# A state-space mixer's convolution read from PSUM, silu of z from PSUM, and softplus split into plain VectorE operations

## The chip, the cores and the metric

The kernel runs on one core of one Trainium2 chip. The metric is the device time of one execution in microseconds; before the change its median over three runs is 2587.27 us (2585.74 to 2589.32). Engines are named as the profile names them: PE (TensorE), PEld (its weight loads), DVE (VectorE), ACT (ScalarE), POOL (GpSimd), SP (SyncE).

## The reference, cut to what matters

An audio tower: patch embedding, attention, a mixture of experts, then a stack of four state-space (Mamba) layers, and a second mixture of experts. There are 64 sequences of T = 23 tokens, N = 1472 tokens in all, of width 192. The change touches only the state-space layers' mixer:

```python
xz = einsum('bld,ed->ble', u, in_proj_w);  x, z = split(xz, 2)      # 384 channels each
xp = pad(x, 3 zeros ahead of each sequence)
x = sum(conv_w[:, k] * xp[:, k:k + L, :] for k in range(4)) + conv_b
x = silu(x)
dt, Bm, Cm = split(einsum(x, x_proj_w))                              # 12, 16, 16
dt = softplus(einsum(dt, dt_proj_w) + dt_proj_b)
h = exp(dt * A) * h + (dt * x) * B       # along the sequence, for 16 states
y = sum over states(h * C) + x * D_skip
y = y * silu(z)
return einsum(y, out_proj_w)
```

## The kernel before

The function `state_space` does all four layers. A layer's 1472 tokens are cut into NC = 4 chunks of CT = 368 columns (16 whole sequences of 23), so there are 16 chunks n = 0 to 15 in the whole stack. The 384 inner channels lie as DT3 = 3 blocks d of 128 partitions, so a tile "over all channels" is 128 x 1104. For each chunk there are DS = 16 states s, and each engine runs one program step per state:

- DVE, step s: `feed(s+1)` (state_in = dt_x times B, B read from a PSUM bank), then the scan of state s (hs = decay * h + state_in, two SBUF inputs), then what `start` puts in that step for the next chunk.
- POOL, step s: c_states = states times C, once scan s is done (`scanned`); after step 5 the gate of the chunk before, y times silu(z).
- ACT, step s: three decays exp(dt * A), up to four states ahead of the scans, then the copy of C out of PSUM (c_repeated), which waits for PE's `spread_c(s)`.
- PE, step s: `spread_b(s+1)`, `spread_c(s)` (which waits for the copy of C of state s-1), `reduce(s-3)` (the sum over states, which waits for POOL's c_states of s-3), then what `start` puts there.

While the 16 states of chunk n run, every engine also works on the start of chunk n+1: layer norm, projection into x and z (six parts m = 0 to 5, in turn in banks 6 and 7; m = 0 to 2 are x, 3 to 5 are z), convolution, silus, `project_x` (dt, B, C), `split_bc` (B and C in three bf16 parts, on DVE), `project_dt`, softplus. The table `AT` says in which step s each piece is issued. All queues are in order; engines wait for each other by semaphores. Chunk 0's start has no states beside it, and chunk 15's states have no start beside them: 15 chunks carry both.

Before, `store_in` (ACT) copies each part of the projection out of PSUM: x into `padded` (the tile conv_in, with three zero columns ahead of each sequence), z into zs. ACT's `first_tap` writes conv (the tile conv_sum), DVE's `convolve` adds three taps for each d from `padded`. ACT's `silus` waits for all z and all taps; then PE's `project_x`. PE may overwrite a projection bank once ACT has copied it (`in_stored`). Softplus of v is max(v, 0) + log(1 + exp(-|v|)) with a correction for the rounding of 1 + exp: ACT takes |v| and exp, DVE in step 13 forms u = 1 + e and the rounding lost, ACT takes log u, DVE in step 14 subtracts lost and adds max(v, 0) to give dt, then dt_x.

## Time and profile before

| | |
|---|---|
| median of three runs | 2587.27 us (2585.74 to 2589.32) |
| profiled execution, first to last instruction (its span) | 2585.3 us |
| DVE busy in the span | 1852.2 us, 72% |
| PE busy | 1810.3 us, 70% |
| POOL busy | 1018.9 us, 39% |
| ACT busy | 983.6 us, 38% |
| scans of the state-space layers | start from 723.6 to 2258.9 us |
| mean granted TensorE clock | 0.815 of full speed |

The profiled execution's own time is given only as its span. An instruction's duration runs from its issue on its engine to its end, so it holds the time in which it is held up by another engine at a memory port; time waiting for a semaphore is shown apart, as idle time with the engine and line that ended it. In the rows PE's fp32 matmuls are counted twice (x2 is one matmul of the program).

### The profile page before, as it was taken

The page shows a single profiled execution, that of the slowest core. Times are in us where ns is not written, and L with a number is a line of the kernel's source. Part 1 is how long each engine was busy: PE and PEld are TensorE (multiplying, and loading weights), DVE is VectorE, ACT ScalarE, POOL GpSimd, SP SyncE. Part 2 cuts the span into 40 slices and gives each one's busy share as a digit, 9 for nine tenths or more (in the row PEclk, how much of TensorE's full clock was granted, in tenths as well). Part 3 has the DMA queues.
Part 4 walks back from the last instruction along what each step waited for, and adds up shares of the span by engine and source line. Part 5 has one row for each costly group of instructions (what it writes and reads, how often), then busy time and mean ns, then how long its engine had stood idle before and what let it go on. Part 6 is the DMA issues. An engine that isn't in the chain of part 4 may idle for free. (4 is left out here: it accounts for less than half of the span.)

```text
span 2585.3 us, 23963 instructions
## 1 busy us (share of the span) xinstructions
PE 1810.3 (70%) x7388; PEld 1141.5 (44%) x7388; DVE 1852.2 (72%) x1740; ACT 983.6 (38%) x1985; POOL 1018.9 (39%) x463
## 2 busy tenths in 40 slices
PE   7988991886566766766765765766766766673993
PEld 3566771554333333433433432433333333343993
DVE  3165531111599999999999999999999999932343
ACT  0122331111354544544544544544544545321331
POOL 3122203001234554554554553554554554813003
PEclk9898965998577887887887888888888888875897
DMA  9100002231100000000000000000000000033112
GB/s 213 56 1 0 0 0 83 59 88 50 43 1 0 0 0 11 1 0 6 0 0 11 1 0 6 0 0 11 1 0 5 1 0 0 0 73 122 37 40 68
DMA packets 34635, 64.08 MB, mean 25 GB/s; under 512 B 6988, under 2 KB 28512, under 8 KB 33304
## 3 DMA queue, kind: packets, MB, share of 16 engines
q1 hardware_dynamic: 27875, 50.93, 7.4%
q0 software_dynamic: 6656, 11.91, 1.5%
q8 instruction: 48, 0.79, 0.1%
q14 instruction: 56, 0.46, 0.1%
HBM read 45.59 MB, written 17.20 MB: 24 GB/s over the span
## 5 line engine op out<-in xcount | busy, mean ns | idle before, releaser
L1797 POOL TENSOR_TENSOR c_states<-states,c_repeated 128x1104 f32<-128x1104 f32 x256 | 753.0, 2947 | 770.8 <-DVE states L1760 744.8
L1760 DVE TENSOR_TENSOR_SCAN states<-decay,state_in 128x1104 f32<-128x1104 f32 x256 | 790.6, 3089 | 1.3 <-DVE state_in L1746 1.3
L1506 PE MATMUL banks<-c_states,const_ident 128*128 128x368 f32 x1536 | 641.7, 563 | 141.2 <-DVE y L1729 83.4
L1506 PEld LDWEIGHTS banks<-c_states,const_ident 128*128 128x128 f32 x1536 | 339.6, 229 | 339.9 <-DVE y L1729 89.0
L1642 ACT ACTIVATE decay<-dt,a_neg 128x352 f32<-128x352 f32 x768 | 393.2, 576 | 85.1 <-DVE dt L1700 84.4
L1746 DVE TENSOR_TENSOR state_in<-dt_x,banks 128x1104 f32<-128x1104 f32 x256 | 329.3, 1287 | 14.6 <-PE banks L1494 11.5
L1648 ACT ACTIVATE c_repeated<-banks 128x368 f32<-128x368 f32 x256 | 119.1, 465 | 227.4 <-PE banks L1499 227.0
L1670 DVE SCALAR_TENSOR_TENSOR conv_sum<-conv_in,layer_conv,conv_sum 128x368 f32<-128x368 f32 x144 | 179.4, 1256 | 11.0 <-ACT conv_sum L1569 7.6
L1433 PE MATMUL banks<-ss_un,layer_in 96*128 96x368 f32 x384 | 141.1, 508 | 30.3 <-ACT ss_un L1550 30.3
L967 DVE TENSOR_TENSOR moe_expert_hidden<-moe_gate_silu,banks 128x460 f32<-128x460 f32 x32 | 20.3, 633 | 195.3 <-ACT moe_gate_silu L949 195.3
L1499 PE MATMUL banks<-bc_parts,const_spread 96*128 96x368 bf16 x256 | 91.3, 356 | 61.7 <-ACT c_repeated L1648 61.7
L1494 PE MATMUL banks<-bc_parts,const_spread 96*128 96x368 bf16 x256 | 90.1, 353 | 62.1 <-DVE state_in L1746 58.5
L106 PE MATMUL banks<-resid,const_mean 96*96 96x368 f32 x64 | 42.4, 815 | 123.6 <-DVE resid L1735 121.3
L923 PE MATMUL banks<-moe_slot_inputs,moe_expert_in 96*128 96x460 f32 x256 | 114.6, 607 | 18.0 <-issue 15.3
L1181 POOL DMA_INDIRECT combine_gathered<-results,moe_gather_rows x48 | 45.9, 957 | 187.0 <-PEq L1158 163.6
L1433 PEld LDWEIGHTS banks<-ss_un,layer_in 96*128 96x128 f32 x384 | 77.8, 206 | 88.1 <-issue 51.6
L1440 PE MATMUL banks<-conv_silu,layer_conv 128*44 128x368 f32 x96 | 59.6, 792 | 72.1 <-ACT conv_silu L1576 72.1
L295 PE MATMUL banks<-patches,patch_w 96*96 96x368 f32 x256 | 81.3, 481 | 17.4 <-DVE patches L270 17.4
L1078 PE MATMUL banks<-moe_slot_inputs,moe_tile_in 96*128 96x128 f32 x720 | 90.6, 285 | 1.0 <-ACT moe_slot_inputs L1095 1.0
L1078 PEld LDWEIGHTS banks<-moe_slot_inputs,moe_tile_in 96*128 96x128 f32 x720 | 89.1, 201 | 1.9 <-ACT moe_slot_inputs L1095 1.9
L978 POOL DMA_DIRECT2D results<-moe_expert_results x8 | 10.2, 1269 | 188.9 <-DVE moe_expert_results L959 188.9
L923 PEld LDWEIGHTS banks<-moe_slot_inputs,moe_expert_in 96*128 96x128 f32 x256 | 52.8, 210 | 71.8 <-issue 70.6
(251 smaller groups left out, 2558.5 us busy)
## 6 DMA issues: line engine op xcount, KB each, us to landing
signal<-in_x SPq DMA_DIRECT2D x4, 2109.4 KB, 16.9
moe_expert_in<-in_moe_in SPq DMA_DIRECT2D x8, 768.0 KB, 7.8
moe_all_in<-in_moe_in SPq DMA_DIRECT2D x1, 4608.0 KB, 24.1
moe_all_out<-in_moe_out SPq DMA_DIRECT2D x1, 4608.0 KB, 35.5
moe_expert_out<-in_moe_out SPq DMA_DIRECT2D x8, 384.0 KB, 8.9
slots<-zeros SPq DMA_DIRECT2D x1, 2880.0 KB
moe_slot_rows<-slots SPq DMA_DIRECT2D x30, 96.0 KB, 1.9
results<-moe_tile_results SPq DMA_DIRECT2D x30, 96.0 KB, 1.6
```

Source lines behind the costliest of these rows:

```text
L923: mm = pe.matmul(banks[2 * (n % 2) + part][:, 0:CAP], wi[e % 2][:, k, o:o + 128], xt[e % 2][:, k], start=(k == 0), stop=(k == 1))
L1078: mm = pe.matmul(banks[2 * u + h // FIRST][:, h % FIRST * TS:(h % FIRST + 1) * TS], wi[u][:, k, h * 128:(h + 1) * 128], xt[u][:, k], start ...
L1433: mm = pe.matmul(banks[6 + m % 2][:, 0:CT], in_w[:, k, m * 128:(m + 1) * 128], un[:, k], start=(k == 0), stop=(k == 1))
L1494: pe.matmul(banks[3 + s % 2][:, 0:CT], consts["spread"][:, s], bc[:, c % 2], start=True, stop=True).then_inc(b_spread, 1)
L1499: pe.matmul(banks[5][:, 0:CT], consts["spread"][:, DS + s], bc[:, c % 2], start=True, stop=True).then_inc(c_spread, 1)
L1506: mm = pe.matmul(banks[d][:, 0:CT], consts["ident"][:], prod[:, s % DEEP, d * CT:(d + 1) * CT], start=(s == 0), stop=(s == DS - 1))
L1642: last = act.activation(da[:, s % DEEP, d, :, 1:], dt[:, c % 2, d].rearrange("p (b t) -> p b t", t=T)[:, :, 1:], ACT.Exp, scale=a_neg[:, d ...
L1648: act.activation(cs[:, s % DEEP], banks[5][:, 0:CT], ACT.Copy).then_inc(c_stored, 1)
L1670: dve.scalar_tensor_tensor(out, padded[:, d, :, k:k + T], conv_w[:, d, k:k + 1], out, ALU.mult, ALU.add).then_inc(tapped, 1)
L1746: dve.tensor_tensor(dbx[:, s % DEEP].rearrange("p (d t) -> p d t", d=DT3), dtx[:, c % 2], banks[3 + s % 2][:, 0:CT].unsqueeze(1).broadcast ...
L1760: dve.tensor_tensor_scan(hs[:, s % DEEP], da[:, s % DEEP].rearrange("p d b t -> p (d b t)"), dbx[:, s % DEEP], 0.0, ALU.mult, ALU.add).the ...
L1797: pool.tensor_tensor(prod[:, s % DEEP].rearrange("p (d t) -> p d t", d=DT3), hs[:, s % DEEP].rearrange("p (d t) -> p d t", d=DT3), cs[:, s ...
```

## The change

It does three things. (1) The copies of the projection out of PSUM go: `store_in` and `padded` are removed. ACT's `first_tap` reads the bank directly (with the last tap's weight, which has no shift) and DVE's three taps read it too, with the output shifted and shortened (22, 21 and 20 of 23 columns of each sequence) in place of the padding. A bank is now free when DVE's last tap of it is done (`tapped`) or when z's silu of it is done (`z_silued`), so PE's later parts wait for these. (2) ACT's silu of z is three instructions that read PSUM. (3) Softplus: ACT writes max(v, 0) (Relu) and |v| (Abs) straight from PSUM, then exp, then log(1 + e) with no visit to DVE between; DVE does five operations in step 14 and none in step 13. `AT` moves with this.

```diff
@@ AT
-    "mean": 0, "sum squares": 1, "spread": 4, "project": (7, 7, 8, 9, 9, 10), "x": 11, "dt": (11, 12, 12),
+    "mean": 0, "sum squares": 1, "spread": 4, "project": (7, 7, 9, 9, 10, 10), "x": 11, "dt": (11, 12, 12),
     "project out": 14,
-    "square": 1, "root": 3, "affine": 6, "store": (7, 7, 8, 9, 9, 10), "first tap": (7, 8, 8), "silus": 10,
-    "low rank": 10, "store mid": 13, "soften": 12, "log": 14,
-    "centre": 0, "eps": 2, "scale": 5, "convolve": (8, 8, 9), "split": 10, "plus one": 13,
-    "finish": 14, "mixed": 15, "skip": 2,
+    "square": 1, "root": 3, "affine": 6, "first tap": (7, 7, 9), "silus": 10,
+    "low rank": 10, "store mid": 13, "soften": 12,
+    "centre": 0, "eps": 2, "scale": 5, "convolve": (7, 8, 9), "split": 10, "finish": 14, "mixed": 15, "skip": 2,
     "gate": 5,
@@ PE, project_in
-                if m >= 2:
-                    pe.wait_ge(in_stored, Z * n + m - 1)
+                if 2 <= m < 2 + DT3:
+                    pe.wait_ge(tapped, TAPS * (DT3 * n + m - 1) + 1)
+                elif m >= 2:
+                    pe.wait_ge(z_silued, DT3 * n + m - 1 - DT3)
@@ ACT (store_in, which copied the parts out of PSUM, is removed)
             def first_tap(n, d):
-                act.wait_ge(in_stored, Z * n + d + 1)
-                if d == 0:
-                    act.wait_ge(dt_fixed, n + 1)
-                act.activation(conv[:, d].rearrange("p (b t) -> p b t", t=T), padded[:, d, :, 0:T], ACT.Identity,
-                               bias=conv_b[:, d:d + 1], scale=conv_w[:, d, 0:1]).then_inc(tap0, 1)
+                act.wait_ge(in_summed, Z * n + d + 2)
+                if d == 0 and not is_first(n):
+                    act.wait_ge(conv_silued, n)
+                act.activation(conv[:, d], banks[6 + d % 2][:, 0:CT], ACT.Identity,
+                               bias=conv_b[:, d:d + 1], scale=conv_w[:, d, DCONV - 1:DCONV]).then_inc(tap0, 1)
 
             def silus(n, c):
-                act.wait_ge(in_stored, Z * n + Z)
-                act.activation(zs[:, c % 2], zs[:, c % 2], ACT.Silu).then_inc(z_silued, 1)
+                if not is_early(n):
+                    act.wait_ge(gated, n - 1)
+                for d in range(DT3):
+                    act.wait_ge(in_summed, Z * n + DT3 + d + 2)
+                    act.activation(zs[:, c % 2, d], banks[6 + (DT3 + d) % 2][:, 0:CT], ACT.Silu).then_inc(z_silued, 1)
                 act.wait_ge(tapped, TAPS * DT3 * (n + 1) + 1)
                 act.activation(xa[:, c % 2], conv[:], ACT.Silu).then_inc(conv_silued, 1)
@@ ACT, soften
                 for d in range(DT3):
                     act.wait_ge(dt_summed, DT3 * n + d + 2)
-                    act.activation(xb[:, d], banks[7 - d % 2][:, 0:CT], ACT.Identity, bias=dt_b[:, d:d + 1]).then_inc(dt_stored, 1)
+                    act.activation(xb[:, d], banks[7 - d % 2][:, 0:CT], ACT.Relu, bias=dt_b[:, d:d + 1])
+                    act.activation(eb[:, d], banks[7 - d % 2][:, 0:CT], ACT.Abs, bias=dt_b[:, d:d + 1]).then_inc(dt_stored, 1)
                 act.wait_ge(dt_stored, DT3 * (n + 1) + 1)
-                act.activation(eb[:], xb[:], ACT.Abs).then_inc(dt_absed, 1)
-                act.wait_ge(dt_absed, n + 1)
                 act.activation(eb[:], eb[:], ACT.Exp, scale=-1.0).then_inc(dt_exped, 1)
-
-            def soften_log(n):
-                act.wait_ge(dt_lost, n + 1)
-                act.activation(ub[:], ub[:], ACT.Ln).then_inc(dt_logged, 1)
+                act.wait_ge(dt_exped, n + 1)
+                act.activation(lb[:], eb[:], ACT.Ln, bias=1.0).then_inc(dt_logged, 1)
@@ DVE, convolve
                 out = conv[:, d].rearrange("p (b t) -> p b t", t=T)
+                raw = banks[6 + d % 2][:, 0:CT].rearrange("p (b t) -> p b t", t=T)
                 for k in range(1, DCONV):
                     if k > 1:
                         dve.wait_ge(tapped, TAPS * (DT3 * n + d) + k)
-                    dve.scalar_tensor_tensor(out, padded[:, d, :, k:k + T], conv_w[:, d, k:k + 1], out, ALU.mult,
-                                             ALU.add).then_inc(tapped, 1)
+                    dve.scalar_tensor_tensor(out[:, :, k:], raw[:, :, 0:T - k], conv_w[:, d, DCONV - 1 - k:DCONV - k], out[:, :, k:],
+                                             ALU.mult, ALU.add).then_inc(tapped, 1)
@@ DVE, softplus (soften stood in step 13)
-            def soften(n):
-
                 dve.wait_ge(dt_exped, n + 1)
-                dve.tensor_scalar(ub[:], eb[:], 1.0, None, ALU.add).then_inc(dt_one, 1)
-                dve.wait_ge(dt_one, n + 1)
-                dve.scalar_tensor_tensor(lost[:], ub[:], -1.0, eb[:], ALU.add, ALU.subtract).then_inc(dt_lost, 1)
-
-            def finish_dt(n, c):
-
+                dve.tensor_scalar(lost[:], eb[:], 1.0, -1.0, ALU.add, ALU.add).then_inc(dt_step, 1)
+                dve.wait_ge(dt_step, 3 * n + 1)
+                dve.tensor_tensor(lost[:], eb[:], lost[:], ALU.subtract).then_inc(dt_step, 1)
+                dve.wait_ge(dt_step, 3 * n + 2)
+                dve.tensor_tensor(lost[:], xb[:], lost[:], ALU.add).then_inc(dt_step, 1)
+                dve.wait_ge(dt_step, 3 * n + 3)
                 dve.wait_ge(dt_logged, n + 1)
-                dve.tensor_tensor(lost[:], ub[:], lost[:], ALU.subtract).then_inc(dt_fixed, 1)
-                dve.wait_ge(dt_fixed, n + 2)
-                dve.scalar_tensor_tensor(dt[:, c % 2], xb[:], 0.0, lost[:], ALU.max, ALU.add).then_inc(dt_ready, 1)
+                dve.tensor_tensor(dt[:, c % 2], lb[:], lost[:], ALU.add).then_inc(dt_ready, 1)
```

On DVE, from the scan of state 7 on, the order before is this (L1746 is the feed, L1760 the scan, L1670 the taps, L1680 the first operation of `split_bc`):

```order
L1760 SCALAR_TENSOR_TENSOR states<-decay,state_in 128x1104
L1670 SCALAR_TENSOR_TENSOR conv_sum<-conv_in,layer_conv,conv_sum 128x368 x6
L1746 TENSOR_TENSOR state_in<-dt_x,banks 128x1104
L1760 SCALAR_TENSOR_TENSOR states<-decay,state_in 128x1104
L1670 SCALAR_TENSOR_TENSOR conv_sum<-conv_in,layer_conv,conv_sum 128x368 x3
L1746 TENSOR_TENSOR state_in<-dt_x,banks 128x1104
L1760 SCALAR_TENSOR_TENSOR states<-decay,state_in 128x1104
L1680 CAST bc_parts<-banks 32x368
```

The first scan of this piece is that of state 8: six taps behind scan 8, three behind scan 9, and the split behind scan 10. After the change, from the scan of state 7 (L1735 is the scan, L1721 the feed, L1649 the taps, L1659 the split):

```order
L1735 SCALAR_TENSOR_TENSOR states<-decay,state_in 128x1104
L1649 SCALAR_TENSOR_TENSOR conv_sum<-banks,layer_conv,conv_sum 128x16x22
L1649 SCALAR_TENSOR_TENSOR conv_sum<-banks,layer_conv,conv_sum 128x16x21
L1649 SCALAR_TENSOR_TENSOR conv_sum<-banks,layer_conv,conv_sum 128x16x20
L1721 TENSOR_TENSOR state_in<-dt_x,banks 128x1104
L1735 SCALAR_TENSOR_TENSOR states<-decay,state_in 128x1104
```

The three taps of one d now stand behind each of the scans 7, 8 and 9, one group a step, and the split stays behind scan 10.

On PE, before, from the last projection of x (L1433 is the projection, x2 one part m; L1494 and L1499 spread B and C, L1506 is `reduce`, L1440 `project_x`):

```order
L1433 MATMUL banks<-ss_un,layer_in 128x368 x2
L1494 MATMUL banks<-bc_parts,const_spread 128x368
L1499 MATMUL banks<-bc_parts,const_spread 128x368
L1506 MATMUL banks<-c_states,const_ident 128x368 x3
L1433 MATMUL banks<-ss_un,layer_in 128x368 x4
L1494 MATMUL banks<-bc_parts,const_spread 128x368
L1499 MATMUL banks<-bc_parts,const_spread 128x368
L1506 MATMUL banks<-c_states,const_ident 128x368 x3
L1433 MATMUL banks<-ss_un,layer_in 128x368 x2
L1494 MATMUL banks<-bc_parts,const_spread 128x368
L1499 MATMUL banks<-bc_parts,const_spread 128x368
L1506 MATMUL banks<-c_states,const_ident 128x368 x3
```

These are m = 2 in step 8, m = 3 and 4 in step 9, m = 5 in step 10, and the spreads and `reduce` of step 11, behind which `project_x` stands. After the change (L1429 projects, L1490, L1495 and L1502 are the spreads and `reduce`, L1436 `project_x`):

```order
L1429 MATMUL banks<-ss_un,layer_in 128x368 x4
L1490 MATMUL banks<-bc_parts,const_spread 128x368
L1495 MATMUL banks<-bc_parts,const_spread 128x368
L1502 MATMUL banks<-c_states,const_ident 128x368 x3
L1429 MATMUL banks<-ss_un,layer_in 128x368 x4
L1490 MATMUL banks<-bc_parts,const_spread 128x368
L1495 MATMUL banks<-bc_parts,const_spread 128x368
L1502 MATMUL banks<-c_states,const_ident 128x368 x3
L1436 MATMUL banks<-conv_silu,layer_conv 44x368 x3
```

Now m = 2 and 3 stand in step 9 and m = 4 and 5 in step 10, ahead of step 11's spreads and `reduce(8)`, which stand ahead of `project_x` as before.

## Rows read from the trace of the kernel before

**Rows 1.** Line L1703 (dt_x, once a chunk): duration ns min/median/max, first and last start.

```profile
L1703 DVE TENSOR_TENSOR dt_x<-dt,conv_silu x16: 1307/1308/1309, 719.7 to 2182.3; 128x1104 f32<-128x1104 f32 x16
```

**Rows 2.** Groups of DVE, window 812:2182.3: busy us, mean ns, then idle before.

```profile
L1760 DVE TENSOR_TENSOR_SCAN states<-decay,state_in 128x1104 f32<-128x1104 f32 x224 | 683.5, 3051 | 1.3 <-DVE state_in L1746 1.3
...
L1670 DVE SCALAR_TENSOR_TENSOR conv_sum<-conv_in,layer_conv,conv_sum 128x368 f32<-128x368 f32 x126 | 164.7, 1316 | 3.0
...
L1680 DVE CAST bc_parts<-banks 32x368 bf16<-32x368 f32 x14 | 7.4, 529 | 21.3 <-PE banks L1440 21.3
```

**Rows 3.** Groups of POOL, the same window.

```profile
L1797 POOL TENSOR_TENSOR c_states<-states,c_repeated 128x1104 f32<-128x1104 f32 x224 | 651.4, 2913 | 654.5 <-DVE states L1760 628.5 <-PE banks L1506 16.4 <-ACT c_repeated L1648 9.7
```

**Rows 4.** Single lines, whole span: duration in ns min/median/max, first and last start.

```profile
L1760 DVE TENSOR_TENSOR_SCAN states<-decay,state_in x256: 2441/2970/4701, 723.6 to 2258.9; 128x1104 f32<-128x1104 f32 x128
...
L1797 POOL TENSOR_TENSOR c_states<-states,c_repeated x256: 2508/2532/4695, 726.2 to 2265.9; 128x1104 f32<-128x1104 f32 x128
...
L1670 DVE SCALAR_TENSOR_TENSOR conv_sum<-conv_in,layer_conv,conv_sum x144: 572/602/2798, 695.2 to 2148.4; 128x368 f32<-128x368 f32 x144
...
L1746 DVE TENSOR_TENSOR state_in<-dt_x,banks x256: 1270/1289/1306, 721.1 to 2254.3; 128x1104 f32<-128x1104 f32 x128
...
L1729 DVE SCALAR_TENSOR_TENSOR y<-conv_silu,layer_out,banks x48: 565/583/598, 831.9 to 2272.8; 128x368 f32<-128x368 f32 x48
...
L1693 DVE SCALAR_TENSOR_TENSOR dt_rounding<-conv_sum,dt_exp x16: 1309/3506/3512, 714.5 to 2170.4; 128x1104 f32<-128x1104 f32 x16
...
L1698 DVE TENSOR_TENSOR dt_rounding<-conv_sum,dt_rounding x16: 1274/1276/1308, 717.0 to 2177.4; 128x1104 f32<-128x1104 f32 x16
```

**Rows 5.** Timeline of DVE and POOL, states 7 to 10: start us, us, [idle before].

```profile
1440.60 3.51 DVE L1760 TENSOR_TENSOR_SCAN states<-decay,state_in 128x1104 f32<-128x1104 f32 x1
...
1441.77 12.08 POOL L1797 TENSOR_TENSOR c_states<-states,c_repeated 128x1104 f32<-128x1104 f32 x3
...
1444.04 1.27 DVE L1746 TENSOR_TENSOR state_in<-dt_x,banks 128x1104 f32<-128x1104 f32 x1
...
1445.23 3.52 DVE L1760 TENSOR_TENSOR_SCAN states<-decay,state_in 128x1104 f32<-128x1104 f32 x1
...
1448.68 8.00 DVE L1670 SCALAR_TENSOR_TENSOR conv_sum<-conv_in,layer_conv,conv_sum 128x368 f32<-128x368 f32 x6
...
1460.17 3.98 DVE L1670 SCALAR_TENSOR_TENSOR conv_sum<-conv_in,layer_conv,conv_sum 128x368 f32<-128x368 f32 x3
...
1469.07 0.53 DVE L1680 CAST bc_parts<-banks 32x368 bf16<-32x368 f32 x1 [1.33 <-PE banks L1440]
```

**Rows 6.** Timeline of DVE and POOL, softplus in step 14.

```profile
1492.39 1.28 DVE L1698 TENSOR_TENSOR dt_rounding<-conv_sum,dt_rounding 128x1104 f32<-128x1104 f32 x1
...
1492.55 3.49 POOL L1797 TENSOR_TENSOR c_states<-states,c_repeated 128x1104 f32<-128x1104 f32 x1 [4.83 <-DVE states L1760]
...
1493.70 3.50 DVE L1700 SCALAR_TENSOR_TENSOR dt<-dt_in,dt_rounding 128x1104 f32<-128x1104 f32 x1
```

**Rows 7.** Timeline of PE, steps 9 to 11.

```profile
1446.49 2.12 PE L1506 MATMUL banks<-c_states,const_ident 128*128 128x368 f32 x6 [1.36 <-POOL c_states L1797]
...
1453.10 1.40 PE L1433 MATMUL banks<-ss_un,layer_in 96*128 96x368 f32 x4
...
1457.95 0.33 PE L1494 MATMUL banks<-bc_parts,const_spread 96*128 96x368 bf16 x1 [3.45 <-DVE state_in L1746]
...
1465.46 3.57 PE L1440 MATMUL banks<-conv_silu,layer_conv 128*44 128x368 f32 x6 [3.47 <-ACT conv_silu L1576]
```

**Rows 8.** PE by stretch: length, busy (x), granted clock (1.00 is full), DMA.

```profile
1443.40:1454.60 11.20, 9.74 (x33) 1.00 0.00 0
1458.00:1462.00 4.00, 3.98 (x8) 0.57 0.00 0
```

**Rows 9.** Timeline of ACT, softplus in step 12 (three dt parts, then exp).

```profile
1476.20 1.19 ACT L1595 ACTIVATE dt_in<-banks,layer_conv 128x368 f32<-128x368 f32 x2 [2.34 <-PE banks L1450]
...
1478.57 1.12 ACT L1599 ACTIVATE dt_exp<-dt_exp 128x1104 f32<-128x1104 f32 x1
```

More of the change, by code:

```diff
@@ L1316, in state_space @@
         un = sb("ss_un", [DH, 2, CT])
-        padded = sb("conv_in", [128, DT3, CB, T + DCONV - 1])
         conv = sb("conv_sum", [128, DT3, CT])
@@ L1326, in state_space @@
         eb = sb("dt_exp", [128, DT3, CT])
-        ub = conv
+        lb = sb("dt_log", [128, DT3, CT])
         lost = sb("dt_rounding", [128, DT3, CT])
@@ L1346, in state_space @@
         in_summed = sem("in_summed")
-        in_stored = sem("in_stored")
         tap0 = sem("conv_tap0")
@@ L1358, in state_space @@
         dt_stored = sem("dt_in_stored")
-        dt_absed = sem("dt_absed")
         dt_exped = sem("dt_exped")
-        dt_one = sem("dt_plus_one")
-        dt_lost = sem("dt_rounding_ready")
         dt_logged = sem("dt_logged")
-        dt_fixed = sem("dt_log_fixed")
+        dt_step = sem("dt_step")
         dt_ready = sem("dt_ready")
@@ L1436, in project_x @@
             def project_x(n, c):
-                pe.wait_ge(in_stored, Z * n + Z)
+                pe.wait_ge(z_silued, DT3 * n + DT3)
                 pe.wait_ge(conv_silued, n + 1)
@@ L1611, in start @@
                     affine(n, l)
-                for m in range(Z):
-                    if s == AT["store"][m]:
-                        store_in(n, c, m)
                 for d in range(DT3):
@@ L1625, in start @@
                     soften(n)
-                if s == AT["log"]:
-                    soften_log(n)
             def states(n, l, c):
@@ L1657, in _ @@
         def _(dve):
-            start_at_one(dve, added, skipped, tapped, dt_fixed)
-            dve.memset(da[:, :, :, :, 0:1], 0.0)
-            dve.memset(padded[:, :, :, 0:DCONV - 1], 0.0).then_inc(zeroed, 1)
+            start_at_one(dve, added, skipped, tapped)
+            dve.memset(da[:, :, :, :, 0:1], 0.0).then_inc(zeroed, 1)
             dve.wait_ge(zeroed, 1)
@@ L1718, in start @@
                     split_bc(n, c)
-                if s == AT["plus one"]:
-                    soften(n)
                 if s == AT["finish"]:
@@ L1786, in gate @@
                 pool.wait_ge(skipped, DT3 * (n + 1) + 1)
-                pool.wait_ge(z_silued, n + 1)
+                pool.wait_ge(z_silued, DT3 * (n + 1))
                 pool.tensor_tensor(yg[:], yg[:], zs[:, c % 2], ALU.mult).then_inc(gated, 1)
```

12 lines of the change are left out of this document (1 added, 11 removed).

## The prediction, written before the run

> **What bounds the kernel now.** I read the groups of DVE and POOL over fourteen chunks first, then single lines with their spread of durations, then the timeline of one chunk with both engines side by side, then PE and its clock in the same stretch. dt_x is made once a chunk, at 719.7 to 2182.3 us [rows 1]: 15 intervals of 97.5 us each, so the stage that the change touches takes 1,463 us of the 2585.3. There DVE hardly waits for anyone by semaphore: about 1.5 us a chunk at the split, for PE's `project_x` (21.3 us in 14 times) [rows 2]. POOL waits 628.5 us for scans [rows 3]. So DVE sets the pace.
>
> But DVE isn't working all that time. A scan takes 2.44 us at best and 3.05 on average, up to 4.7; a tap 0.60 at the median, 1.32 on average, up to 2.80 [rows 2, 4]. The largest tap is 2.2 us over the median, nearly one c_states of POOL (2.53) [rows 4]. The timeline shows the same: six taps take 8.00 us instead of 3.6, three take 3.98 instead of 1.8 [rows 5], 4.4 and 2.2 us of holding up. Which operations are held up? Those whose two tensor inputs both lie in SBUF: scans, taps, the two scalar_tensor_tensor of softplus (1.31 in chunk 0 without POOL beside it, 3.51 otherwise). Never held up: the 256 feeds (1.27 to 1.31) and the 48 of line L1729 (0.57 to 0.60), though it is the same operation as a tap, with the same size and a weight pointer in SBUF; one of its two tensors is in PSUM [rows 4]. POOL's operation runs alone or beside DVE work with a PSUM operand; with the rest it takes turns. The bound is thus DVE's work plus that part of POOL's which nothing on DVE covers.
>
> **The change, part 1: taps from PSUM.** No trace of before has a tap with its first tensor in PSUM and the second in SBUF. The nearest row is L1729, the same operation with the places exchanged: 0.58. Below it a shorter output (320 columns against 368) could take it to about 0.50, above it a tap as before costs 0.60 plus its share of hold-ups, 1.32. I take 0.58, 1.75 for three, and never held up.
>
> Walk one chunk from the end of scan 7, 1440.60 + 3.51 = 1444.11, called 0 [rows 5]. POOL then has three operations in a row (12.08 us) since the gate behind state 5 put it behind: c_states(6) waits for that end. Feed to scan is 1.19 (1444.04 to 1445.23), a scan 2.45 [rows 4, 5].
> - Before: scan 8, six taps, scan 9, three taps, scan 10, and the split starts at 1469.07, that is 24.96, after 1.33 of idle [rows 5]; scan 10 ended at 23.6.
> - After: taps of d = 0 to 1.75, feed to 2.95. POOL does c_states(6) to 2.53 and, being behind, at once (7) to 5.06. Scan 8 waits for it and ends at 7.5. Taps of d = 1 to 9.25, feed to 10.45, with c_states(8) under them (to 10.0). Scan 9 to 12.9, taps of d = 2 to 14.65, feed to 15.85 over c_states(9), scan 10 to 18.3.
>
> Hold-ups of 1.07 + 4.4 + 2.2 become one of 2.1: DVE is at the split 5.3 us earlier.
>
> **Part 2: the wait that takes their place.** PE may now project part m = 3 only when the taps of d = 1 are done, m = 4 when those of d = 2 are. PE's queue is in order, and behind m = 4 and 5 stand the spreads and `reduce(8)`, then `project_x`, for which the split waits. PE's prices: `reduce` 2.12 for six passes (pitch 0.31), one part 1.40 (pitch 1.25) at full clock; `project_x` 3.57, six passes of 0.6 [rows 7]. Its clock: 1.00 in the busy stretch to 1454.6, then, after PE sat idle for 3.45 us [rows 7], 0.57 of full over four busy microseconds, nearly all at 1.2 GHz [rows 8]. In the new order PE does `reduce(6)` from 1446.49 and m = 2 until about 5.9, then waits for the taps of d = 1 until 9.25: 3.4 us idle, as long as the gap that cost the clock. So m = 3 at the low level takes 2.4 (to 11.65), two spreads 0.6, and `reduce(7)` six passes of which I count three low, as the clock came back after four us in rows 8: to about 14.6. Then m = 4 starts at 14.65 with the taps of d = 2 just done, to 15.9; m = 5 to 17.15; spreads 0.3; `reduce(8)` 1.9, to 19.4; `project_x` at full clock 1.9, to 21.3; with two semaphores the split starts at 21.5. ACT's last silu of z (about 0.6, as one part in rows 9) and conv silu (1.12, as the exp of the same size there) end at 18.9 and stay under `reduce(8)`. If `project_x` runs low it is 23.2. DVE idles 3.2 us there, twice what it did, and c_states(10) runs in it. Gain at the split: 24.96 - 21.5 = 3.4 us, with bounds 1.7 (low) and 5.3 (as little idle as before).
>
> ACT loses the six copies of the projection. DVE waited for none of them, so I cost that at nothing: the cover is that ACT makes decays up to four states ahead of the scans.
>
> **Part 3: softplus.** DVE's own work is the same: two scalar_tensor_tensor of 1.31 and one tensor_tensor of 1.28 become three tensor_tensor of 1.28 [rows 4], and the tensor_scalar remains. Hold-ups before: 2.2 for L1693 in step 13 and 2.2 for L1700 in step 14 [rows 4, 6]. L1698, a plain tensor_tensor with both inputs in SBUF, was never held up, 1.27 to 1.31 in all 16. One could think that the plain form is immune. Rows 6 speak against it: POOL's c_states, issued at 1492.55 behind it, took 3.49 instead of 2.53, about as if it stood still until L1698 ended at 1493.67. L1698 only came first. After the change tensor_scalar comes first in step 14, POOL goes next, the first tensor_tensor waits 2.2. And scan 14, which used to follow L1693 with POOL already done, now follows scan 13 and a feed directly: it waits 2.53 - 1.2 = 1.3. So 4.4 of hold-ups become 3.5: 0.9, less the odd tenth for semaphores, 0.8 a chunk.
>
> The Trainium skill ("SBUF — State Buffer", "Who interferes with whom") says that a DVE instruction with two SBUF inputs contends with a GpSimd instruction that reads SBUF, whatever its form, and that issue order decides who waits; L1698 alone seems to say otherwise, the delayed c_states behind it says that the rule holds. By the rule part 3 is worth 0.8 a chunk, by L1698's durations alone 3.0.
>
> ACT in step 12: Relu and Abs for each d are six of 0.6 instead of three and an Abs of 1.12, and log (1.12) now follows the exp there: 0.7 + 1.12 = 1.8 us more ahead of the decays of state 13. ACT waited 2.34 for PE between its first and second part [rows 9], where the first Abs fits; and scan 13 waits for POOL anyway, 1.3. I take 0 for the rest; without that cover it is up to 1.8 a chunk.
>
> **The sum.** 15 chunks of 3.4 + 0.8 = 4.2 are 63. Chunk 0's start, with no states beside it: log (1.12) no longer stands between DVE operations and the Abs of the whole is half the price; against it the projection now waits for taps. I take 2, from 0 to 4. 2585.3 - 65 = 2520.3 of the profiled execution; the median of the runs is 2.0 above its span, so **2522 us**.
>
> **Rivals.**
> - *A, the split keeps up* (0.12): PE keeps its full clock over the 3.4 us gap (in rows 7 a gap of 1.36 did no harm, 3.45 did), DVE idles no more than now. 5.3 + 0.8 = 6.1 a chunk: 94, 2493.
> - *B, the low clock or ACT eats more* (0.15): `project_x` at 0.6 a pass as today (1.7 more), or the decays of state 13 late by up to 1.8. 2.5 down to 0.7 a chunk: 2548 to 2575. For it: `project_x` is low now. Against: now it follows an idle stretch of 3.47 [rows 7], then it follows `reduce(8)`.
> - *C, slower* (0.05): the clock doesn't come back between the waits. Then `reduce(7)` ends at 15.85, m = 4 and 5 take 2.4 each, spreads 0.6, `reduce(8)` and `project_x` 3.6 each, and the split starts at 28.6, 3.7 later than now. Less 0.8, 2.9 a chunk: 2587.3 + 43 - 2 = 2628. It turns slower once the split starts after 25.8. Against it: four busy microseconds brought the clock back in rows 8.
> - *D, the change doesn't do what it says* (0.04): taps with PSUM as first tensor still take turns with POOL. Then each of three groups can meet an operation; my walk gives the end of the taps of d = 2 at 22.6 and the split 6.9 behind, at 29.5: 4.5 lost, 0.8 gained, 2587.3 + 56 - 2 = 2641. Against: L1729, 48 times.
> - *E, plain tensor_tensor isn't held up* (0.06): 2.2 more a chunk, 33: 2489.
> - My forecast (0.58), its own range 2505 to 2545.
>
> Faster by over 0.2% (5 us, about what a measurement can tell): forecast, A, E and nearly all of B, 0.87; within 0.2%: 0.04; slower: 0.09. The range reaches over A and E below and into B above, 2488 to 2556.
>
> **What would show it.** Right: taps of 0.5 to 0.6 with none above 0.7; six taps no longer 8 us; tap groups beside running c_states; the idle ahead of the split up from 1.5 to about 3 us a chunk, ended by PE's `project_x`; PE idle about 3 us ahead of its parts m = 3 to 5, ended by the taps; one tensor_tensor of 3.5 in step 14, the others 1.3; dt_x every 93.3 us. Wrong: taps of 2.8; scans 12 to 14 waiting for decays; a split that waits over 6 us. What would upset the sum most is PE's order behind the wait for the taps of d = 1: it is a walk with the clock's return guessed from one stretch.

## The result, and the profile of the changed kernel

The changed kernel takes 2526.48 us (median of four runs, 2517.8 to 2531.89) against 2588.3 for the kernel before beside it (four runs, 2585.74 to 2593.6). The ratio is 0.976, its 95% interval 0.9737 to 0.9783: faster, and 4.5 us from the 2522 that was predicted.

In the changed kernel L1735 is the scan, L1721 the feed, L1649 the taps, L1659 the split, L1670 to L1677 softplus on DVE, L1680 dt_x, L1772 c_states; on PE L1429 projects, L1502 is `reduce` and L1436 `project_x`. Engine totals of its profile's page. PE, ACT and POOL move little; DVE's falls by 110.4 us, from 1852.2, since busy time includes the time in which an operation is held up:

```profile
PE 1793.7 (71%) x7388; PEld 1136.7 (45%) x7388; DVE 1741.8 (69%) x1739; ACT 951.1 (38%) x1953; POOL 967.2 (38%) x463
```

Single lines over the whole span of the changed kernel (duration in ns min/median/max, first and last start), which answer to [rows 1, 4]:

```profile
L1680 DVE TENSOR_TENSOR dt_x<-dt,conv_silu x16: 1307/1307/1310, 729.6 to 2132.1; 128x1104 f32<-128x1104 f32 x16
...
L1649 DVE SCALAR_TENSOR_TENSOR conv_sum<-banks,layer_conv,conv_sum x144: 550/554/584, 705.5 to 2095.5; 128x352 f32<-128x352 f32 x48, 128x336 f32<-128x336 f32 x48, 128x320 f32<-128x320 f32 x48
...
L1672 DVE TENSOR_TENSOR dt_rounding<-dt_exp,dt_rounding x16: 1309/3506/3511, 725.6 to 2125.9; 128x1104 f32<-128x1104 f32 x16
...
L1674 DVE TENSOR_TENSOR dt_rounding<-dt_in,dt_rounding x16: 1307/1308/1310, 726.9 to 2129.4; 128x1104 f32<-128x1104 f32 x16
```

dt_x comes every (2132.1 - 729.6) / 15 = 93.50 us, against 97.51 before [rows 1]: 4.01 us a chunk. No tap is above 0.584 us, where one reached 2.80 before [rows 4]. And one plain tensor_tensor of softplus, L1672, is held up to 3.51 us while L1674, the same operation with the same size, is not: in the chunk shown below POOL's c_states had ended by then.

Groups of DVE over the fourteen chunks after the first (812 to 2132 us; busy us, mean ns, then idle before), which answer to [rows 2]:

```profile
L1735 DVE TENSOR_TENSOR_SCAN states<-decay,state_in 128x1104 f32<-128x1104 f32 x224 | 706.0, 3152 | 7.4 <-issue 7.4
...
L1649 DVE SCALAR_TENSOR_TENSOR conv_sum<-banks,layer_conv,conv_sum 128x352 f32<-128x352 f32 (+2 forms) x126 | 70.3, 558 | 3.0
...
L1659 DVE CAST bc_parts<-banks 32x368 bf16<-32x368 f32 x14 | 7.4, 528 | 59.5 <-PE banks L1436 59.5
```

These rows, beside [rows 2, 4], are the ledger of a chunk on DVE. Taps are no longer held up, (1.316 - 0.602) x 9 = -6.4 us; each is 0.04 shorter, -0.4; softplus is held up once rather than twice, -2.2. Against that the sixteen scans are held up more, (3.152 - 3.051) x 16 = +1.6; the split waits 59.5 / 14 = 4.25 for PE rather than 1.52, +2.7; scans wait 0.5 for decays, +0.4. The sum is -4.3 by rows, -4.0 by dt_x.

The profiled execution is 55.2 us shorter (2585.3 to 2530.1), less than 15 x 4.01 + 2.6 for chunk 0. The state-space stage, from PE's first mean to the last of its own work, shrank by 64.8 us: 60.2 in the fifteen intervals, 2.6 in chunk 0's start and about 2 behind the last dt_x, which I didn't look into. But in this one execution the stages ahead of it, which the change doesn't touch, ended 12.5 us later (PE's first mean at 687.9 instead of 675.4), and what lies behind took 2.9 less. It is also the longest of the four runs, 2531.89.

One chunk of the changed kernel in the timeline (start us, duration, idle before in brackets), DVE and POOL from scan 7 to the end of softplus, which answers to [rows 5, 6]:

```profile
1422.60 3.53 DVE L1735 TENSOR_TENSOR_SCAN states<-decay,state_in 128x1104 f32<-128x1104 f32 x1
1426.06 1.74 DVE L1649 SCALAR_TENSOR_TENSOR conv_sum<-banks,layer_conv,conv_sum 128x352 f32<-128x352 f32 x3
...
1428.93 4.31 DVE L1735 TENSOR_TENSOR_SCAN states<-decay,state_in 128x1104 f32<-128x1104 f32 x1
1433.16 1.74 DVE L1649 SCALAR_TENSOR_TENSOR conv_sum<-banks,layer_conv,conv_sum 128x352 f32<-128x352 f32 x3
...
1441.27 2.45 DVE L1735 TENSOR_TENSOR_SCAN states<-decay,state_in 128x1104 f32<-128x1104 f32 x1
1447.13 0.53 DVE L1659 CAST bc_parts<-banks 32x368 bf16<-32x368 f32 x1 [3.40 <-PE banks L1436]
...
1463.83 3.80 DVE L1735 TENSOR_TENSOR_SCAN states<-decay,state_in 128x1104 f32<-128x1104 f32 x1
1467.55 0.70 DVE L1670 TENSOR_SCALAR dt_rounding<-dt_exp 128x1104 f32<-128x1104 f32 x1
1468.29 3.50 DVE L1672 TENSOR_TENSOR dt_rounding<-dt_exp,dt_rounding 128x1104 f32<-128x1104 f32 x1
1471.83 1.31 DVE L1674 TENSOR_TENSOR dt_rounding<-dt_in,dt_rounding 128x1104 f32<-128x1104 f32 x1
...
1423.79 7.14 POOL L1772 TENSOR_TENSOR c_states<-states,c_repeated 128x1104 f32<-128x1104 f32 x2
```

With scan 7's end as 0 (1426.13), scan 8 ends at 7.1, scan 10 at 17.6 and the split starts at 21.0. POOL's two c_states start at 1423.79, wait for scan 7 and then run under the taps and the feed; scan 8 waits for the second, 4.31 instead of 2.45.

The same chunk on PE, which answers to [rows 7]:

```profile
1428.50 3.78 PE L1502 MATMUL banks<-c_states,const_ident 128*128 128x368 f32 x6 [3.90 <-POOL c_states L1772]
...
1434.96 1.50 PE L1429 MATMUL banks<-ss_un,layer_in 96*128 96x368 f32 x4 [1.41 <-DVE conv_sum L1649]
...
1440.20 2.74 PE L1429 MATMUL banks<-ss_un,layer_in 96*128 96x368 f32 x8 [1.57 <-DVE conv_sum L1649]
...
1445.04 2.05 PE L1436 MATMUL banks<-conv_silu,layer_conv 128*44 128x368 f32 x6
```

And the next chunk, which is not the same:

```profile
1521.53 3.52 PE L1502 MATMUL banks<-c_states,const_ident 128*128 128x368 f32 x6 [3.98 <-POOL c_states L1772]
...
1533.22 3.94 PE L1429 MATMUL banks<-ss_un,layer_in 96*128 96x368 f32 x8 [1.57 <-DVE conv_sum L1649]
...
1541.84 0.53 DVE L1659 CAST bc_parts<-banks 32x368 bf16<-32x368 f32 x1 [5.10 <-PE banks L1436]
...
1554.75 2.67 DVE L1735 TENSOR_TENSOR_SCAN states<-decay,state_in 128x1104 f32<-128x1104 f32 x1 [1.06 <-issue]
```

PE in four stretches of these two chunks (length, busy (x), granted clock, DMA), which answers to [rows 8]:

```profile
1428.50:1432.10 3.60, 3.60 (x7) 0.54 0.00 0
1440.20:1447.10 6.90, 6.89 (x22) 1.00 0.00 0
...
1534.00:1541.80 7.80, 7.80 (x21) 0.78 0.00 0
```

The chunks come in two kinds, in turn: 93.0 us, with 3.40 of idle ahead of the split, and 94.7 us, with 5.10 there and 1.06 ahead of scan 13. In both kinds `reduce(6)` runs mostly at the low clock (1.2 GHz), 3.78 and 3.52 us, behind 3.90 and 3.98 us of idle on PE; nobody on DVE's path waits for it, and part m = 3 is at full clock again. In the short kind the parts m = 4 and 5 take 2.74 at full clock. In the long kind the clock falls a second time, and the same two parts take 3.94, behind an idle stretch of only 1.57, which the short kind has too: the granted clock is 1.00 from 1533.2 to 1534.0 and 0.50 from 1535.0 to 1538.0. The split is 1.7 later, and so are ACT's steps of softplus, behind which the decays of state 13 stand: ACT makes them from 1553.13 to 1554.66, and scan 13 starts at 1554.75 (the profile puts this wait down to issue). That wait costs nothing by itself: in the short kind the same scan meets POOL's c_states and takes 3.80, in the long kind it waits 1.06 and takes 2.67, and from the feed's start to the scan's end both take 5.00. The 1.7 between the kinds is the split's.

### The profile page after: what moved, and what is told of

Its sections match the earlier page's. It is cut to its first block and busy times, and to the rows that moved or that the text cites. A ratio compares the mean times of both kernels' runs of the same rounds, so it can differ in the third digit from the quotient of the medians.

```text
span 2530.1 us, 23877 instructions
## 1 busy us (share of the span) xinstructions
PE 1793.7 (71%) x7388; PEld 1136.7 (45%) x7388; DVE 1741.8 (69%) x1739; ACT 951.1 (38%) x1953; POOL 967.2 (38%) x463
## 5 line engine op out<-in xcount | busy, mean ns | idle before, releaser
L1772 POOL TENSOR_TENSOR c_states<-states,c_repeated 128x1104 f32<-128x1104 f32 x256 | 701.1, 2742 | 760.0 <-DVE states L1735 740.9
L1735 DVE TENSOR_TENSOR_SCAN states<-decay,state_in 128x1104 f32<-128x1104 f32 x256 | 812.0, 3172 | 8.5 <-issue 8.5
L1502 PE MATMUL banks<-c_states,const_ident 128*128 128x368 f32 x1536 | 636.6, 559 | 158.2 <-DVE y L1704 83.2
L1502 PEld LDWEIGHTS banks<-c_states,const_ident 128*128 128x128 f32 x1536 | 335.5, 226 | 351.8 <-DVE y L1704 89.1
L1721 DVE TENSOR_TENSOR state_in<-dt_x,banks 128x1104 f32<-128x1104 f32 x256 | 329.2, 1286 | 16.1 <-PE banks L1490 13.0
L1429 PE MATMUL banks<-ss_un,layer_in 96*128 96x368 f32 x384 | 152.6, 540 | 76.3 <-DVE conv_sum L1649 44.3
L1429 PEld LDWEIGHTS banks<-ss_un,layer_in 96*128 96x128 f32 x384 | 77.8, 213 | 148.9 <-DVE conv_sum L1649 65.6
L1495 PE MATMUL banks<-bc_parts,const_spread 96*128 96x368 bf16 x256 | 91.1, 356 | 65.9 <-ACT c_repeated L1627 65.9
L1490 PE MATMUL banks<-bc_parts,const_spread 96*128 96x368 bf16 x256 | 90.8, 356 | 23.7 <-DVE state_in L1721 19.7
L1495 PEld LDWEIGHTS banks<-bc_parts,const_spread 96*128 96x128 bf16 x256 | 27.3, 107 | 136.4 <-ACT c_repeated L1627 90.2
L1649 DVE SCALAR_TENSOR_TENSOR conv_sum<-banks,layer_conv,conv_sum 128x352 f32<-128x352 f32 x144 | 80.4, 559 | 10.2 <-ACT conv_sum L1553 6.8
```

Of the source, the lines that this page charges most:

```text
L1429: mm = pe.matmul(banks[6 + m % 2][:, 0:CT], in_w[:, k, m * 128:(m + 1) * 128], un[:, k], start=(k == 0), stop=(k == 1))
L1490: pe.matmul(banks[3 + s % 2][:, 0:CT], consts["spread"][:, s], bc[:, c % 2], start=True, stop=True).then_inc(b_spread, 1)
L1495: pe.matmul(banks[5][:, 0:CT], consts["spread"][:, DS + s], bc[:, c % 2], start=True, stop=True).then_inc(c_spread, 1)
L1502: mm = pe.matmul(banks[d][:, 0:CT], consts["ident"][:], prod[:, s % DEEP, d * CT:(d + 1) * CT], start=(s == 0), stop=(s == DS - 1))
L1721: dve.tensor_tensor(dbx[:, s % DEEP].rearrange("p (d t) -> p d t", d=DT3), dtx[:, c % 2], banks[3 + s % 2][:, 0:CT].unsqueeze(1).broadcast ...
L1735: dve.tensor_tensor_scan(hs[:, s % DEEP], da[:, s % DEEP].rearrange("p d b t -> p (d b t)"), dbx[:, s % DEEP], 0.0, ALU.mult, ALU.add).the ...
```

## The experiments

The theory is that of the prediction: DVE and POOL take turns where an operation of DVE has two tensors in SBUF, the taps leave this by having one in PSUM, and part of that is given back in a longer wait of the split for PE. The rivals are that the gain lies in what the change moves (one group of taps behind each scan, the copies gone from ACT) and not in PSUM; that softplus brings the bulk, or 2.2 us a chunk more than I took; and, for the two kinds of chunk, that they follow from their place in the loop and not from what PE's clock did before. Each run is compared with the kernel before on the same chip: the two halves, the taps from SBUF and the order with the silu first with a median of 2588.17 us (eight runs), the two with little work on POOL and the two with extra matmuls with 2586.1 (nine).

**One half alone.** The convolution and the silus as changed, softplus as it was (with a tile of its own for u = 1 + e):

```diff
@@ against the changed kernel: ACT, soften
-                    act.activation(xb[:, d], banks[7 - d % 2][:, 0:CT], ACT.Relu, bias=dt_b[:, d:d + 1])
-                    act.activation(eb[:, d], banks[7 - d % 2][:, 0:CT], ACT.Abs, bias=dt_b[:, d:d + 1]).then_inc(dt_stored, 1)
+                    act.activation(xb[:, d], banks[7 - d % 2][:, 0:CT], ACT.Identity, bias=dt_b[:, d:d + 1]).then_inc(dt_stored, 1)
...
@@ DVE, step 13 and step 14
+                dve.scalar_tensor_tensor(lost[:], ub[:], -1.0, eb[:], ALU.add, ALU.subtract).then_inc(dt_lost, 1)
...
+                dve.scalar_tensor_tensor(dt[:, c % 2], xb[:], 0.0, lost[:], ALU.max, ALU.add).then_inc(dt_ready, 1)
```

> The convolution and the silu of z as in the change, softplus as before (two scalar_tensor_tensor, log behind DVE's step 13), in a tile of its own. Theory (the gain comes from taps with one PSUM input, which no longer take turns with POOL): nearly all of the gain but the 0.8 us a chunk of softplus, so about 48 us faster than before, 2535 to 2545. Rival 1 (the gain is softplus in plain operations): under 15 us faster, over 2570. Chance for the theory 0.8.

Measured: 2546.52 us, ratio 0.9848 (0.9827 to 0.987), just above the 2535 to 2545 that I expected; dt_x every 94.37 us, 3.14 less than before. The split's idle is 62.7 us in 14 times, like the whole change.

**The other half alone.** The convolution and the silus of the kernel before, softplus as changed:

```diff
@@ against the changed kernel: AT and PE's wait; store_in and padded are back
-    "mean": 0, "sum squares": 1, "spread": 4, "project": (7, 7, 9, 9, 10, 10), "x": 11, "dt": (11, 12, 12),
+    "mean": 0, "sum squares": 1, "spread": 4, "project": (7, 7, 8, 9, 9, 10), "x": 11, "dt": (11, 12, 12),
...
-                if 2 <= m < 2 + DT3:
-                    pe.wait_ge(tapped, TAPS * (DT3 * n + m - 1) + 1)
-                elif m >= 2:
-                    pe.wait_ge(z_silued, DT3 * n + m - 1 - DT3)
+                if m >= 2:
+                    pe.wait_ge(in_stored, Z * n + m - 1)
```

> The kernel before with the changed softplus alone; copies, padded tile and taps from SBUF stay. Theory: two hold-ups of 2.2 us become one of 2.2 and one of 1.3, 0.8 us a chunk, 12 us faster, 2570 to 2582. Rival 1 (a plain tensor_tensor of two SBUF inputs is never held up): 3 us a chunk or more, 45 us faster, about 2543. A third case, that log and the split Relu and Abs make the decays of state 13 late by up to 1.8 us a chunk: up to 15 us slower than before.

Measured: 2579.22 us, ratio 0.9966 (0.9952 to 0.998); dt_x every 96.81 us, 0.70 less. The first tensor_tensor of softplus in this kernel:

```profile
L1685 DVE TENSOR_TENSOR dt_rounding<-dt_exp,dt_rounding x16: 1309/3508/3514, 720.9 to 2170.8; 128x1104 f32<-128x1104 f32 x16
```

The plain form is held up like the other, 3.51 us, and 1.31 only in chunk 0, where POOL has nothing to do. The halves, 3.14 + 0.70 = 3.84, make up the 4.01 but for 0.17; the convolution is four fifths of it. In whole time both came out short of what I had expected, 41.6 us for 48 and 9 for 12.

**PSUM or the new order?** The changed kernel with one more copy on ACT, from which the taps read:

```diff
+                act.activation(rawc[:, d], banks[6 + d % 2][:, 0:CT], ACT.Copy)
                 act.activation(conv[:, d], banks[6 + d % 2][:, 0:CT], ACT.Identity,
...
-                raw = banks[6 + d % 2][:, 0:CT].rearrange("p (b t) -> p b t", t=T)
+                raw = rawc[:, d].rearrange("p (b t) -> p b t", t=T)
```

> The changed kernel with one thing undone: ACT also copies each part of x to SBUF (three copies of 0.48 us a chunk) and the three taps of each d read that copy instead of the bank. Order, waits, tap count and sizes are those of the change. Theory: taps take turns with POOL again, single taps of up to 2.8 us come back, the taps of d = 2 end later and the split with them; from my walk 2641, at least 2590. Rival 2 (the gain comes from the new order or from the copies left out, not from where the tap's input lies): within 10 us of the changed kernel, 2520 to 2540.

Measured: 2619.53 us, ratio 1.0108 (1.0086 to 1.013), about 1% slower than before, beyond the interval; dt_x every 99.36 us. Its scans, taps and split over 812 to 2222 us, as above:

```profile
L1737 DVE TENSOR_TENSOR_SCAN states<-decay,state_in 128x1104 f32<-128x1104 f32 x226 | 693.9, 3070 | 3.2 <-issue 3.2
...
L1651 DVE SCALAR_TENSOR_TENSOR conv_sum<-conv_raw,layer_conv,conv_sum 128x352 f32<-128x352 f32 (+2 forms) x126 | 191.0, 1516 | 3.0
...
L1661 DVE CAST bc_parts<-banks 32x368 bf16<-32x368 f32 x14 | 7.4, 529 | 47.7 <-PE banks L1437 47.7
```

and one chunk's three groups of taps:

```profile
1467.90 6.09 DVE L1651 SCALAR_TENSOR_TENSOR conv_sum<-conv_raw,layer_conv,conv_sum 128x352 f32<-128x352 f32 x3
...
1477.48 3.88 DVE L1651 SCALAR_TENSOR_TENSOR conv_sum<-conv_raw,layer_conv,conv_sum 128x352 f32<-128x352 f32 x3
...
1484.87 3.89 DVE L1651 SCALAR_TENSOR_TENSOR conv_sum<-conv_raw,layer_conv,conv_sum 128x352 f32<-128x352 f32 x3
```

The taps are the same instructions at the same places; only where their first tensor lies differs. They are held up by 4.4, 2.1 and 2.1 us, two POOL operations and one and one. So the change's order together with PE's wait for the taps, which this kernel keeps, is a loss by itself: each of three groups can now meet an operation, and the wait for PE is there as well. PSUM is what pays, 93 us between this kernel and the changed one. The extra copies on ACT aren't the reason: the idle ahead of the taps is 3.0 us in 126, as in the changed kernel, and scans wait 3.2 us for decays, less than its 7.4. The Trainium skill ("SBUF — State Buffer", "Who interferes with whom") says that a VectorE instruction with two SBUF inputs contends with a GpSimd instruction that reads SBUF, and one with at most one, outside VectorE's 2-port modes, does not. The trace agrees for scalar_tensor_tensor, 0.558 against 1.516 us on average, and the next pair of runs for the scan, 2.447 against 3.051.

**POOL nearly taken away**, from before and from the changed kernel. Both leave out most of POOL's arithmetic: c_states and the gate are made for 23 of the 368 columns of each block:

```diff
-                pool.tensor_tensor(yg[:], yg[:], zs[:, c % 2], ALU.mult).then_inc(gated, 1)
+                pool.tensor_tensor(yg[:, :, 0:T], yg[:, :, 0:T], zs[:, c % 2, :, 0:T], ALU.mult).then_inc(gated, 1)
...
-                                       hs[:, s % DEEP].rearrange("p (d t) -> p d t", d=DT3),
+                                       hs[:, s % DEEP].rearrange("p (d t) -> p d t", d=DT3)[:, :, 0:T],
```

> The kernel before with POOL's multiplication (c_states) and gate cut to one sixteenth of their columns (23 of each 368), so a part of the sums over states and of the gate is left out; everything on DVE, ACT and PE stays. It measures the chunk without POOL at the shared memory port; only the spacing of dt_x counts here, not the whole time. Theory: single scans at 2.45 and taps at 0.60 throughout, and the chunk shrinks from 97.5 us by the hold-ups, 9.6 of scans, 6.4 of taps and 4.4 of softplus, to about 77.

> The changed kernel with the same cut on POOL. Theory (the whole gain lies in fewer hold-ups, and the wait ahead of the split is a price paid for it): without POOL nothing is left to gain and the price stays, so the chunk is longer than in the run before this one, by 2 to 4 us, about 80. Rival 2 (part of the gain is from the copies left out or the new order): still shorter by 1 us or more a chunk.

Measured, one run each: 2272.85 us and dt_x every 78.10 us for before, 2326.18 us and 81.22 for the changed kernel. Scan and split of before without POOL's length (812 to 1894 us), then of the changed kernel (812 to 1943):

```profile
L1760 DVE TENSOR_TENSOR_SCAN states<-decay,state_in 128x1104 f32<-128x1104 f32 x221 | 540.8, 2447 | 23.2 <-issue 23.2
...
L1680 DVE CAST bc_parts<-banks 32x368 bf16<-32x368 f32 x14 | 7.4, 529 | 19.1 <-PE banks L1440 19.1
```

```profile
L1735 DVE TENSOR_TENSOR_SCAN states<-decay,state_in 128x1104 f32<-128x1104 f32 x222 | 543.4, 2448 | 32.3 <-issue 31.5 <-DVE state_in L1721 0.8
...
L1659 DVE CAST bc_parts<-banks 32x368 bf16<-32x368 f32 x14 | 7.4, 529 | 65.1 <-PE banks L1436 65.1
```

No scan is held up any more (2.45 on average). The chunk of the kernel before is 78.10, not 77: scans now wait 23.2 us for decays in the fourteen chunks, where they waited 1.3. With nothing to take turns with, the change makes the kernel 3.1 us a chunk slower, 53 us in all. The idle rows say why: (65.1 - 19.1) / 14 = 3.3 more at the split and (32.3 - 23.2) / 14 = 0.65 more for decays, less 0.34 for shorter taps (0.558 against 0.596, nine times) and 0.4 of the feeds' waits for PE. So POOL's work costs the kernel before 97.51 - 78.10 = 19.4 us a chunk and the changed kernel 93.50 - 81.22 = 12.3; 7.1 gained there, 3.1 given back in waits, 4.0 left. These three add up by construction, but the rows give the 7.1 by another way. Each line's mean with POOL less its mean without makes (3.051 - 2.447) x 16 + (1.316 - 0.596) x 9 + 4.4 for softplus = 20.5 of hold-ups before, and (3.152 - 2.448) x 16 + 2.2 = 13.5 in the changed kernel: 7 less, the same. Both runs are single executions of kernels that leave work out.

**Can the wait be shortened?** The silu of the convolution goes ahead of the last two silus of z, `project_x` ahead of m = 5 and `reduce(8)`, the low rank of dt ahead of the last silu of z:

```diff
-    "mean": 0, "sum squares": 1, "spread": 4, "project": (7, 7, 9, 9, 10, 10), "x": 11, "dt": (11, 12, 12),
+    "mean": 0, "sum squares": 1, "spread": 4, "project": (7, 7, 9, 9, 10, 10), "x": 10, "dt": (11, 12, 12),
@@ PE, project_x (and in step 10 it is issued ahead of project_in of m = 5)
-                pe.wait_ge(z_silued, DT3 * n + DT3)
+                pe.wait_ge(z_silued, DT3 * n + 2)
@@ ACT, silus
                 for d in range(DT3):
+                    if d == 1:
+                        act.wait_ge(tapped, TAPS * DT3 * (n + 1) + 1)
+                        act.activation(xa[:, c % 2], conv[:], ACT.Silu).then_inc(conv_silued, 1)
+                    if d == 2:
+                        low_rank(n)
```

> The changed kernel with the wait at the split attacked: the silu of the convolution goes ahead of two of z's three silus on ACT, and PE does project_x in step 10, ahead of part m = 5 and of reduce(8); low rank goes ahead of the last silu of z. Theory (DVE's 3.4 to 5.1 us of idle at the split are on the path): the split starts 3 us earlier, scan 11 may then wait about 1 us for its decays; 2 to 3 us a chunk, 30 to 45 us faster than the changed kernel, 2482 to 2497. Rival 3 (that idle costs nothing, since POOL's c_states(10) runs in it and would hold up scan 11 otherwise): within 10 us of the changed kernel.

Measured: 2497.64 us, ratio 0.9644 (0.9628 to 0.966), faster than both kernels; dt_x every 91.79 us. That is 28.8 us and 1.7 a chunk less than the changed kernel, short of the 30 to 45 and the 2 to 3 that I expected. Scan and split over 812 to 2096 us:

```profile
L1739 DVE TENSOR_TENSOR_SCAN states<-decay,state_in 128x1104 f32<-128x1104 f32 x223 | 710.0, 3184 | 19.9 <-DVE state_in L1725 12.4 <-issue 7.5
...
L1663 DVE CAST bc_parts<-banks 32x368 bf16<-32x368 f32 x14 | 7.4, 529 | 13.5 <-PE banks L1436 13.5
```

and the split in the timeline:

```profile
1421.22 0.53 DVE L1663 CAST bc_parts<-banks 32x368 bf16<-32x368 f32 x1 [0.64 <-PE banks L1436]
...
1422.35 1.04 DVE L1667 CAST bc_mid<-bc_rest 32x368 bf16<-32x368 f32 x1
...
1426.08 2.46 DVE L1739 TENSOR_TENSOR_SCAN states<-decay,state_in 128x1104 f32<-128x1104 f32 x1 [0.79 <-DVE state_in L1725]
...
1424.45 1.55 ACT L1625 ACTIVATE decay<-dt,a_neg 128x352 f32<-128x352 f32 x3
```

The split's idle falls from 59.5 to 13.5 us, 3.3 a chunk, but the chunk only by 1.7. The rest turned into others: scans wait (19.9 - 7.4) / 14 = 0.9 more, are held up 0.5 more (3.184 against 3.152, sixteen times), and the split's second cast, now beside c_states that used to run in the idle time, takes 0.79 on average instead of 0.34. The last two, about 1.0 together, are the trade of the change itself: idle time of DVE was also POOL's time. The 0.9 is another thing. The profile names the feed, but the decays of state 11 end only at 1426.00: on ACT they stand behind the last silu of z, which now comes after part m = 5.

**Is it PE's clock that makes two kinds of chunk?** The changed kernel, and then the kernel of the last experiment, with eleven small matmuls on PE in step 9, whose result is overwritten, so that PE is busy ahead of `reduce(6)`:

```diff
             def spread_c(n, c, s):
                 if not (is_first(n) and s == 0):
                     pe.wait_ge(c_stored, DS * n + s)
+                if s == 9:
+                    for _ in range(11):
+                        pe.matmul(banks[5][:, 0:128], consts["ident"][:], consts["ident"][:], start=True, stop=True)
```

> The changed kernel with eleven idle matmuls (128 columns of the identity, result overwritten) on PE ahead of the spread of C of state 9, in the stretch where PE waits about 4 us for POOL's c_states(6). Theory: the chunks of the changed kernel come in two kinds in turn, 93.0 and 94.7 us, because of the clock that PE has at parts m = 4 and 5 and the stretch behind; kept busy, PE has the full clock there in every chunk, all are of the short kind, the idle ahead of the split is 3.4 us in all, 0.8 us a chunk, 8 to 14 us faster than the changed kernel. Rival 4 (the two kinds come from something else, as the place of the chunk in the loop): the turn stays, within 5 us. Third case: the extra work delays the copy of C and costs up to 10 us.

> The version with project_x ahead (last call) with the same idle matmuls. Theory: its idle ahead of the split is only about 1 us a chunk and PE has less to do behind the last taps, so less to gain: 0 to 8 us faster than that version, 2490 to 2498.

Measured for the first: 2522.72 us, ratio 0.976 (0.9743 to 0.9778), which can't be told from the changed kernel by the whole time; dt_x every 93.21 us, 0.3 less. For the second: 2496.1 us, ratio 0.9659 (0.9641 to 0.9677), dt_x every 91.79 us: nothing. PE and DVE of the first:

```profile
1324.25 2.12 PE L1505 MATMUL banks<-c_states,const_ident 128*128 128x368 f32 x6 [1.45 <-POOL c_states L1775]
1326.21 1.40 PE L1429 MATMUL banks<-ss_un,layer_in 96*128 96x368 f32 x4
...
781.98 0.53 DVE L1662 CAST bc_parts<-banks 32x368 bf16<-32x368 f32 x1 [3.41 <-PE banks L1436]
...
874.92 0.53 DVE L1662 CAST bc_parts<-banks 32x368 bf16<-32x368 f32 x1 [3.41 <-PE banks L1436]
...
969.49 0.53 DVE L1662 CAST bc_parts<-banks 32x368 bf16<-32x368 f32 x1 [4.95 <-PE banks L1436]
```

with PE's clock at full for `reduce(6)` and m = 2, and low behind the next gap, of 3.10 us:

```profile
1323.50:1327.60 4.10, 3.35 (x10) 1.00 0.00 0
1330.70:1332.90 2.20, 2.19 (x5) 0.65 0.00 0
```

`reduce(6)` now takes 2.12 instead of 3.78, but the low clock only moved to m = 3. Long chunks are still there, six of fifteen instead of eight, in no fixed turn (one or two short ones between them). They come about in another way here. The low stretch begins at m = 3 in short and long chunks, and its length differs: in the short chunk above m = 3 and `reduce(7)` take 2.24 and 2.71 us, in the long one that follows (m = 3 at 1423.78) 2.82 and 3.67, and m = 4 starts 1.5 us after the taps of d = 2 are done.

The place in the loop alone doesn't set the kinds, since matmuls with no use change their order; the kernel with the convolution alone has no fixed turn either (idle ahead of the split from 3.40 to 5.10). That it is what PE's clock did before remains, but this is argued and not shown: the experiment didn't remove the long chunks, and the 0.8 us a chunk that I had expected did not come. The length of the gap ahead doesn't decide alone either: behind 3.10 us of idle m = 3 ran low here, and behind the same 3.10 it ran at full clock, 1.50 us, in the kernel with `project_x` ahead (m = 3 at 1411.82). What makes the clock fall in m = 4 of every second chunk of the changed kernel, after 1.57 us of idle, stays open.

## Why the prediction came out right

| step, as the prediction put it | predicted | measured |
|---|---|---|
| a tap with its first tensor in PSUM | 0.58, never held up | 0.55 to 0.58, none |
| end of scan 10, from scan 7's end | 18.3 | 17.6 |
| the split's start | 21.5 | 21.0 and 22.7 in turn |
| idle ahead of the split | 3.2 | 3.40 and 5.10 in turn, mean 4.25 |
| gain of convolution and order | 3.4 | 3.14 (half alone) |
| gain of softplus | 0.8 | 0.70 (half alone) |
| one chunk | 4.2, dt_x every 93.3 | 4.01, every 93.50 |
| chunk 0's start | 2 | 2.6 |
| the stage in the profiled execution | 65 | 64.8, 2 of it behind the last dt_x |

- **Who holds up whom.** The reading that only operations with two SBUF tensors take turns with POOL carried the whole forecast. It rested on L1729 and the feeds [rows 4]; with it the walk put the end of scan 8 at 7.5, where it was 7.1. The copy for the taps shows the other side, 99.36 us a chunk: rival D, for which my walk gave 2641; the run with its condition took 2620.
- **Plain tensor_tensor is not immune.** This came from a delayed c_states in [rows 6], against the 16 short durations of L1698. L1672 at 3.51 us bears it out in both kernels that have it, and rival E falls.
- **The wait that takes the place.** Its size was right within about a microsecond (3.2 against 4.25 on average), its working wasn't. I put the low clock on m = 3 and three passes of `reduce(7)`, behind a gap of 3.4. That gap was only 1.4 to 1.7, and m = 3 ran at full clock. The long gap is one step earlier: m = 2, which stood ahead of `reduce(6)`, now stands behind it, so PE waits 3.90 for c_states(6) instead of 1.36 [rows 7], and `reduce(6)` runs low. Neither low stretch is on the path by the walk or by the trace, so the short chunks come out close: 21.0 for 21.5, since the taps of d = 2 were done 0.6 earlier. The second low stretch of the long chunks, on m = 4 and 5, I didn't see: 22.7, 1.2 later than the walk.
- **Luck in the near hit.** DVE reached the split 0.7 us earlier than in the walk (scan 10 ends at 17.6, not 18.3), and the wait behind it was 1.05 longer on average. These errors have opposite signs, and the near hit of 4.0 against 4.2 owes something to that.
- **Rival B.** Of its two parts, the first (`project_x` low) did not happen in the chunks shown, 2.05 us for six passes in both kinds; another low stretch took its place in every second chunk. The second, decays late by up to 1.8, happens by 1.06 in every second chunk, and costs nothing there: scan 13 would have been held up by POOL for as long, which is the cover that part 3 named.
- **The total.** 15 x 4.01 = 60 and 2.6 for chunk 0 make 63; the medians, 2588.3 and 2526.48, differ by 61.8.
